# Pair features of a recommendation tower: sums in runs of four units instead of two

**Profile.** One profiled execution on the slowest core, in us unless ns is written; L12 is line 12 of the kernel. 1 busy time (PEld: TensorE's weight loads), 2 busy tenths in 40 slices (PEclk: granted clock), 3 DMA queues, 4 the chain that ended last, 5 costly groups with the idle time before them and its releaser, 6 DMA issues.

```text
span 1346.8 us, 15553 instructions
## 1 busy us (share of the span) xinstructions
PE 1271.9 (94%) x6232; PEld 438.3 (33%) x6232; DVE 908.3 (67%) x788; ACT 343.8 (26%) x505; POOL 690.8 (51%) x725
## 2 busy tenths in 40 slices
PE   0399999999999999999999999999999999999999
PEld 0133333333243333333333333333323333333333
DVE  0167878778516778877742787888861677888860
ACT  0342431222213333113032333302221333310101
POOL 7777677777715777777602676776610410100000
PEclk9899999999999999999999999999999999999999
DMA  4122557776205757777512665777610564677610
GB/s 151 27 74 59 129 134 165 165 164 154 68 20 122 155 134 165 168 160 162 134 33 53 141 152 132 169 173 169 152 51 17 114 137 110 148 154 167 141 32 0
DMA packets 49264, 160.10 MB, mean 119 GB/s; under 512 B 15717, under 2 KB 15717, under 8 KB 38953
## 3 DMA queue, kind: packets, MB, share of 16 engines
q0 software_dynamic: 31856, 103.86, 38.7%
q1 hardware_dynamic: 17328, 55.26, 12.4%
q10 hardware_dynamic: 8, 0.01, 0.0%
HBM read 76.22 MB, written 0.01 MB: 57 GB/s over the span
## 4 chain that ended last, share of the span: by engine, by line
PE 64%; POOL 23%; issue 7%; DMA 4%; DVE 1%; ACT 0%; DVEq 0%
PE t_ps L560 32%; POOL rows L369 21%; PE z_ps L586 17%; PE t_ps L599 6%; DMA first_half<-second_half 4%; PE t_ps L611 2%; POOL first_half L376 2%; PE x_ps L540 2%; PE t_ps L554 1%; PE t_ps L602 1%; PE t_ps L555 1%; PE t_ps L619 1%; PE t_ps L561 0%; DVE second_half L524 0%; DVE first_half L524 0%
## 5 line engine op out<-in xcount | busy, mean ns | idle before, releaser
L561 PE MATMUL t_ps<-q,w 64*128 64x512 f32 x1520 | 735.3, 612 | 0.0
L560 PE MATMUL t_ps<-q,w 64*128 64x512 f32 x1520 | 735.2, 612 | 0.1
L369 POOL DMA_INDIRECT rows<-tbl,ids_sb x640 | 613.3, 958 | 195.9 <-issue 194.0
L524 DVE TENSOR_TENSOR plain<-t_ps,q_half 128x1024 f32<-128x1024 f32 x384 | 450.6, 1218 | 125.6 <-PE t_ps L561 113.6
L560 PEld LDWEIGHTS t_ps<-q,w 64*128 64x128 f32 x1520 | 258.5, 186 | 424.6 <-issue 261.6
L376 POOL DMA_DIRECT2D first_half<-second_half x79 | 76.9, 974 | 395.8 <-DVE second_half L524 395.5
L524 DVE TENSOR_TENSOR first_half<-t_ps,q_half 128x1024 f32<-128x1024 f32 x168 | 205.2, 1221 | 104.1 <-PE t_ps L561 102.3
L524 DVE TENSOR_TENSOR second_half<-t_ps,q_half 128x1024 f32<-128x1024 f32 x168 | 204.3, 1216 | 87.4 <-PE t_ps L561 87.4
L561 PEld LDWEIGHTS t_ps<-q,w 64*128 64x128 f32 x1520 | 258.3, 186 | 0.0
L586 PE MATMUL z_ps<-plain,ones 128*32 128x512 f32 x1776 | 252.4, 601 | 2.9 <-ACT z L432 2.8
L401 ACT COPY q<-x_ps 128x512 f32<-128x512 f32 x80 | 46.9, 586 | 519.3 <-PE x_ps L540 519.2
(11 more groups left out here) (31 smaller groups left out, 255.1 us busy)
## 6 DMA issues: line engine op xcount, KB each, us to landing
first_half<-second_half POOLq DMA_DIRECT2D x79, 1024.0 KB
w<-w_steps SPq DMA_DIRECT2D x100, 512.0 KB
rows<-tbl,ids_sb POOLq DMA_INDIRECT x640
w_sb<-w SPq DMA_DIRECT2D x1, 1792.0 KB
w_sb<-w SPq DMA_DIRECT2D x1, 512.0 KB
ids_sb<-ids SPq DMA_DIRECT2D x1, 240.0 KB, 6.9
z_last<-dense_t SPq DMA_DIRECT2D x4, 32.0 KB, 3.3
ids_sb<-ids SPq DMA_DIRECT2D x1, 80.0 KB, 2.0
```

What stands on the lines that cost most here:

```text
L369: nc.gpsimd.indirect_dma_start(rows[:, s, t, h * E:(h + 1) * E], None, tables[2 * k + h], bass.IndirectOffsetOnAxis(idx, axis=0)).then_inc ...
L524: nc.vector.tensor_tensor(out, t_ps[:, SLOT_OF[c, n] % T_SLOTS, :, :], by, ALU.mult)\
L560: nc.tensor.matmul(out[:, 0, :], ws[0:64, 0:P], x[0:64], start=True, stop=True)
L561: last = nc.tensor.matmul(out[:, 1, :], ws[64:128, 0:P], x[64:128], start=True, stop=True)
```

**Timings so far.**

- median of 3 runs: 1349.62 us
- profiled execution, its time and its span: 1348.73 us, 1346.8 us
- granted TensorE clock, mean share: 0.995
- TensorE busy: 1271.9 us, 94%
- VectorE busy: 908.3 us, 67%
- GpSimd busy: 690.8 us, 51%
- ScalarE busy: 343.8 us, 26%
- chain that ended last: PE 64%, POOL 23%, issue 7%, DMA 4%

**Task.**

```python
e = jnp.stack([tbl_0[ids[:, 0]], ..., tbl_39[ids[:, 39]]], axis=1)   # 2048 x 40 fields x 64
p, q = e[:, rowidx], e[:, colidx]                # the 780 pairs i < j of fields
z = jnp.einsum('bie,fie,bif->bi', p, param, q)   # one number a pair: p . (param_pair q)
h = jnp.concatenate([z, dense_ctx], axis=1)      # 2048 x 796
h = jnp.maximum(h @ W_top1 + b_top1, 0.0)        # 512
h = jnp.maximum(h @ W_top2 + b_top2, 0.0)        # 256
y = h @ W_top3
```

**Modification.** Units are summed in groups of four, two steps after the group's end, in one run. A group's last two units of two steps (in the last groups its first two) are "added": each by a DMA of its own, and they are summed in the run of the group behind. So a run has 8 plain tiles of its own group and 4 added tiles of the group ahead, 12 in all. The added buffers hold 4 single units instead of 2 pairs of units. The sums wait tile by tile instead of once for the batch. In each group, the step five after its first is copied by ScalarE from PSUM to its product tile, which frees the slot; VectorE multiplies that tile in place two steps later. ScalarE's splitting of `q` into halves is moved to follow such copies.

```diff
-SUM_LAG, ADDED_LAG = 2, 10
...
+GROUP, LAG = 4, 2
+WHOLE = (NU - 5) // GROUP
+GROUPS = [list(range(GROUP * g, GROUP * g + GROUP)) for g in range(WHOLE)]
+GROUPS += [list(range(GROUP * WHOLE, NU - 3)), list(range(NU - 3, NU))]
...
+ADDED = []
+for _g, _units in enumerate(GROUPS):
+    _both = [u for u in _units if len(UNITS[u]) == 2]
+    _both = _both[-2:] if _g < WHOLE - 1 else _both[:2]
+    ADDED.append(_both if len(_both) == 2 and _g < WHOLE else [])
+DUE = [UNITS[units[-1]][-1] + 1 + LAG for units in GROUPS]
+SUMMED = [[u for u in GROUPS[g] if u not in ADDED[g]] + (ADDED[g - 1] if g else []) for g in range(NG)]
...
-PLAIN_SLOTS, ADDED_SLOTS = 7, 2
+PLAIN_SLOTS, ADDED_SLOTS = 7, 4
...
+def by_dma(c, u):
+    return u in ADDED[GROUP_OF[u]] and (c > 0 or STEPS[UNITS[u][0]][1] >= 5)
+def set_aside(c, n):
+    units = GROUPS[GROUP_OF[UNIT_OF[n]]]
+    return n == UNITS[units[0]][0] + 5 and n + 2 < NS and STEPS[n][0] == "half"
...
-            def add_halves(c, b):
-                s = ADDED_SLOT[c, b]
-                pool.wait_ge(product_ready, c * NS + UNITS[BATCHES[b][1][-1]][-1] + 1)
-                pool.dma_start(first_half[:, s, :, :, :], second_half[:, s, :, :, :], accum_op=ALU.add)\
+            def add_halves(c, u):
+                s = ADDED_SLOT[c, u]
+                pool.wait_ge(product_ready, unit_made(c, u))
+                pool.dma_start(first_half[:, s, :, :], second_half[:, s, :, :], accum_op=ALU.add)\
                     .then_inc(halves_added[s], 16)
...
             for c in range(CHUNKS):
                 for u in range(NU):
-                    if u == BATCHES[BATCH_OF[u]][1][-1] and by_dma(c, BATCH_OF[u]):
-                        add_halves(c, BATCH_OF[u])
+                    if by_dma(c, u):
+                        add_halves(c, u)
                     for row in LOOKUPS.get((c, u), []):
                         lookup(*row)
...
+            def copy_products(c, n):
+                if slot_free(c, n):
+                    act.wait_ge(summed, slot_free(c, n))
+                act.wait_ge(t_ready, c * NS + n + 1)
+                nc.scalar.copy(product_at(c, n), t_ps[:, SLOT_OF[c, n] % T_SLOTS, :, :]).then_inc(copied, 1)
...
-            def sum_features(c, b):
+            def sum_features(c, g):
...
+                    if h == 0 and by_dma(c, u):
+                        pe.wait_ge(halves_added[ADDED_SLOT[c, u]], 16 * ADDS[c, u])
+                    elif h == 0:
+                        pe.wait_ge(product_ready, MADE[c, UNITS[u][half]])
```

More of the change, by code:

```diff
@@ L34 @@
 OWN = [n for n, step in enumerate(STEPS) if step[0] == "own"]
-SUM_LAG, ADDED_LAG = 2, 10
[L41 to L61, removed]
+GROUP, LAG = 4, 2
+WHOLE = (NU - 5) // GROUP
+GROUPS = [list(range(GROUP * g, GROUP * g + GROUP)) for g in range(WHOLE)]
+GROUPS += [list(range(GROUP * WHOLE, NU - 3)), list(range(NU - 3, NU))]
+NG = len(GROUPS)
+GROUP_OF = [g for g, units in enumerate(GROUPS) for _ in units]
+ADDED = []
[5 more added lines that the diff above has]
+SUMMED = [[u for u in GROUPS[g] if u not in ADDED[g]] + (ADDED[g - 1] if g else []) for g in range(NG)]
+SUM_OF = {u: g for g, units in enumerate(SUMMED) for u in units}
 GRAN = 1024
@@ L87, in pairs_of, with place @@
     return [(2 * a + 2, 2 * a + 3), (2 * a, 2 * a + 1)]
-Z_PLACE, Z_ROWS, BLOCK_OF, OPENS, CLOSES = {}, {}, {}, {}, {}
+Z_PLACE, Z_ROWS, BLOCK_OF, OPENS, CLOSES = {}, {}, [], {}, {}
 def _z_places():
-    def rows(units, width):
-        out = [0] * 4
-        for u in units:
+    def place(blk, g, width):
+        for i, u in enumerate(SUMMED[g]):
             for h in range(2):
[L100 to L116, removed]
+                at = (blk, (2 * i + h) % width)
                 Z_PLACE[u, h] = at + (Z_ROWS.get(at, 0),)
                 Z_ROWS[at] = Z_ROWS.get(at, 0) + len(pairs_of(u, h))
-                OPENS.setdefault(at, b)
-                CLOSES[at] = b
+                OPENS.setdefault(at, g)
+                CLOSES[at] = g
+    blk, filled = 0, [0] * 4
+    for g in range(NG):
+        rows = [0] * 4
+        for i, u in enumerate(SUMMED[g]):
+            for h in range(2):
+                rows[(2 * i + h) % 4] += len(pairs_of(u, h))
+        if max(x + y for x, y in zip(filled, rows)) > 32:
+            blk, filled = blk + 1, [0] * 4
+        BLOCK_OF.append(blk)
+        filled = [x + y for x, y in zip(filled, rows)]
+    for g in range(NG):
+        place(BLOCK_OF[g], g, 3 if BLOCK_OF[g] == blk else 4)
     return blk + 1
@@ L125, with _dve_order, unit_made @@
 assert max(Z_ROWS.values()) <= 32
[L126 to L133, removed]
+FIRST_OF = [BLOCK_OF.index(blk) for blk in range(NZ)]
+LAST_OF = [NG - 1 - BLOCK_OF[::-1].index(blk) for blk in range(NZ)]
+def by_dma(c, u):
[3 more added lines that the diff above has]
+    return n == UNITS[units[0]][0] + 5 and n + 2 < NS and STEPS[n][0] == "half"
+DVE_ORDER, MADE, ASIDE = [], {}, {}
+def _dve_order():
+    for c in range(CHUNKS):
+        for n in range(NS):
+            if set_aside(c, n):
+                ASIDE[c, n] = len(ASIDE) + 1
+            else:
+                DVE_ORDER.append((c, n))
+            if n >= 2 and set_aside(c, n - 2):
+                DVE_ORDER.append((c, n - 2))
+    for i, key in enumerate(DVE_ORDER):
+        MADE[key] = i + 1
+_dve_order()
+def unit_made(c, u):
+    return max(MADE[c, n] for n in UNITS[u])
 PLAIN_SLOT, ADDED_SLOT, BEFORE, ADDS = {}, {}, {}, {}
@@ L143, in _product_slots @@
     for c in range(CHUNKS):
-        for b, (kind, units) in enumerate(BATCHES):
-            if kind == "added":
-                ADDED_SLOT[c, b] = len(added) % ADDED_SLOTS
+        for u in range(NU):
+            if u in ADDED[GROUP_OF[u]]:
+                ADDED_SLOT[c, u] = len(added) % ADDED_SLOTS
                 if len(added) >= ADDED_SLOTS:
[L148 to L151, removed]
+                    BEFORE[c, u] = added[-ADDED_SLOTS]
+                added.append((c, u))
+                adds[ADDED_SLOT[c, u]] += by_dma(c, u)
+                ADDS[c, u] = adds[ADDED_SLOT[c, u]]
                 continue
-            for n in range(UNITS[units[0]][0], UNITS[units[-1]][-1] + 1):
+            for n in UNITS[u]:
                 PLAIN_SLOT[c, n] = len(plain) % PLAIN_SLOTS
                 if len(plain) >= PLAIN_SLOTS:
-                    BEFORE[c, b, n] = plain[-PLAIN_SLOTS]
-                plain.append((c, b))
+                    BEFORE[c, u, n] = plain[-PLAIN_SLOTS]
+                plain.append((c, u))
 _product_slots()
@@ L164, in q_place, with aside_from @@
     return c % 2 * TWICE + k if k < TWICE else TWICE + k
+def aside_from(n):
+    return next(i for i in range(n, NS) if set_aside(0, i))
 TURNS, HALVES = {}, {}
+OWN_AT = [FIRST[1] + 2] + [aside_from(n) for n in (FIRST[3] + 2, FIRST[5] + 10, FIRST[7] + 2, FIRST[9] + 2)]
 def _turns():
@@ L188, in _turns @@
         if k % 2 == 1 and d > 0:
-            halve(0, n, d, 0)
+            halve(0, n if d < 6 else aside_from(n), d, 0)
     for c in range(1, CHUNKS):
@@ L193, in _turns @@
         for d in (1, 2):
-            halve(c - 1, 143 + 18 * d if c == 1 else 122 + 20 * d, d, c)
+            halve(c - 1, aside_from(146 + 18 * d if c == 1 else 122 + 20 * d), d, c)
         halve(c, 4, 3, c)
@@ L199, in _turns @@
             if k % 2 == 1:
-                halve(c, n + 2, k // 2, c)
+                halve(c, aside_from(n + 2), k // 2, c)
 _turns()
@@ L230, in _slots @@
 def _slots():
-    made = 0
     def take(key, table, freed):
@@ L246, in _slots @@
             if c < CHUNKS:
-                made += 1
-                take((c, n), SLOT_OF, ("product", made))
+                take((c, n), SLOT_OF, ("copy", ASIDE[c, n]) if set_aside(c, n) else ("product", MADE[c, n]))
 _slots()
@@ L277, in build @@
         plain = sb("plain", [P, PLAIN_SLOTS, 2, B])
-        first_half = sb("first_half", [P, ADDED_SLOTS, 2, 2, B])
-        second_half = sb("second_half", [P, ADDED_SLOTS, 2, 2, B])
+        first_half = sb("first_half", [P, ADDED_SLOTS, 2, B])
+        second_half = sb("second_half", [P, ADDED_SLOTS, 2, B])
         z = sb("z", [P, NZ - 1, B])
@@ L307, in build @@
         product_ready = sem("product_ready")
+        copied = sem("copied")
         halves_added = [sem(f"halves_added{s}") for s in range(ADDED_SLOTS)]
@@ L314, in build, with product_at, slot_free @@
         block = ctx.enter_context(nc.Block())
+        def product_at(c, n):
+            u = UNIT_OF[n]
+            if (c, u) in ADDED_SLOT:
+                return (first_half if n == UNITS[u][0] else second_half)[:, ADDED_SLOT[c, u], :, :]
+            return plain[:, PLAIN_SLOT[c, n], :, :]
+        def slot_free(c, n):
+            u = UNIT_OF[n]
+            if (c, u) in ADDED_SLOT:
+                pc, pu = BEFORE.get((c, u), (0, None))
+            else:
+                pc, pu = BEFORE.get((c, u, n), (0, None))
+            return 0 if pu is None else pc * NG + SUM_OF[pu] + 1
         def piece_bank(c, piece):
@@ L407, in lay_halves @@
```

(84 more changed lines are left out.)

**Predicted.** TensorE was taken to bound most of the time, with GpSimd's gapless DMA issues beside it during lookups. The chunk terms and 5 us off the ends gave 28 us more, less some slack: 1372 us, range 1312 to 1400.

**After the run.** The edit cost 5.8% of the run time.

The changed kernel takes 1429.51 us (1423.9 to 1429.69, four runs) against 1350.01 us: 1.0578 times as long, 95% interval 1.0551 to 1.0606. The profiled execution spans 1427.7 us against 1346.8, at a mean granted TensorE clock of 0.976 against 0.995.

What follows compares the result with a forecast made beforehand.

Steps and rivals of the forecast that it cites:

- an issue costs the same for half the bytes: In lookup stretches, 186 adds instead of 79 at unchanged issue cost: GpSimd's eight steps grow from 11.1 to about 12.5 us.
- Its size by chunk: 20 to 25 us more in each of the first two chunks, nothing in the third, 12 less in the fourth.
- the price of an issue: On GpSimd's stream, an add's issue takes 0.97 us and 0.3 us around it, as a lookup does.
- ScalarE's copy should keep the longer stretches of multiplies from stalling on VectorE: In the longer stretches of multiplies, ScalarE's copy was to prevent stalls on VectorE; no size of its own was given.
- The saving: On TensorE, about 104 fewer runs save 31 us and 112 fewer sum records 12 us: about 43 us of work.

**Why the prediction was right in its direction and too low.**

**The outcome and its main cause.** The kernel became 79 us slower (1350.0 to 1429.5); 1372 was forecast, with a range of 1312 to 1400. The change put more on GpSimd's stream of DMA issues, which already had long stretches without a gap in chunks 0 to 2: 187 adds instead of 79, and slower lookups (1012 ns on average instead of 958). And TensorE's sums came to wait for the adds behind it: 54.4 us of waits for added tiles instead of 12.5. Two parts did it, the split adds and ScalarE's copies, and they add up. With the two adds of a group issued as one the changed kernel took 1381.6 us, without ScalarE's copies 1392.3, with both edits 1345.8: 48 and 37 us apart, 84 together, which is all of the loss and 5 us more.

**Slower, because an issue costs the same for half the bytes: right.** The step said that about 186 adds instead of 79 would lengthen GpSimd's stretches of lookups past TensorE's pace, since half an add takes as long to issue. An add of 512 KB took 1011 ns, one of 1 MB 966. The Trainium skill, "Perfetto Trace Analysis", section "DMA Instruction — SWDGE (GPSIMD)", says that the profiler ends such an instruction when its descriptors are written and not when the data has moved; the trace agrees, with 1.01 us at the issue and 5.1 us (median) to the landing of the 512 KB.

**Its size by chunk: wrong for the third chunk.** Forecast were 20 to 25 us more in each of chunks 0 and 1, nothing in chunk 2, 12 us less in chunk 3 and 5 less at the ends; measured were 26.6, 34.9, 18.1 and 1.4 us more, and the last 36.0 us unchanged. Of this, joining the adds gave back 14.1, 19.4 and 16.1 us in chunks 0 to 2. The averages in tenths hid that chunk 2, too, has stretches in which issues follow each other without a gap: before the change GpSimd issued there for 224 of 318 us. Between lookups an add costs 1.03 us of start-to-start time net, not the 1.3 us that its length and a gap make; and TensorE loses 0.59 to 0.65 us for each microsecond more that GpSimd issues, in four pairs of kernels. So the price of an issue was put too high and the third chunk at nothing, and the two errors about cancel: 49.6 us for the three chunks against 40 to 50. That the sum of these terms came out near is luck.

**"ScalarE's copy should keep the longer stretches of multiplies from stalling on VectorE": the step that failed.** In each group ScalarE copies one step from PSUM to its product tile, which frees the slot. The forecast put this at no cost, and it cost 37 us. It does what was said: in the chunk nearly without lookups the multiplies take 188.8 us without the copies and 182.9 with them (176.8 before). But it costs in two places. First, VectorE then multiplies a copy in SBUF by a tile in SBUF, and lookups that overlap such a product took 1.23 us on average (93 of them) against 0.98 (547); 33 took over 1.2 us, up to 2.0, where none did before. That is 23 us of GpSimd's time beyond what the others took, in just the stream that sets the pace. The Trainium skill, "SBUF — State Buffer", section "Who interferes with whom", has it that a VectorE instruction with two SBUF inputs contends with a GpSimd instruction that reads SBUF, not with one that only writes it; the trace agrees as far as it goes: lookups take their row numbers from an SBUF tile and were held up, eight adds that met such products took 1.03 us against 1.01. With the adds joined, ScalarE made to copy as much for nobody, and VectorE reading PSUM throughout, the lookups stayed at 0.96 us. Second, ScalarE takes its work in order: the copy of step 18 waits for a multiply behind layer 3, and the release of layer 3's PSUM slot waits behind the copy, 4.4 us in each of three chunks. Idle copying alone took the 1345.8 us of the kernel with joined adds and no copies to 1366.9.

**The saving: right where it was counted, and gone elsewhere.** Fewer runs and fewer sum records were to save 43 us, 12 of them in the last chunk. There the runs did shrink by 9.2 us, but the multiplies grew by 6.1 and the transposes, with the wait for ScalarE, by 4.5, and the chunk came out 1.4 us longer. Without the copies the sums saved 10.4 us and the multiplies lost 12.0. The reason is VectorE's pace on three PSUM slots. In that chunk, without the copies, the first three of eight multiplying steps on end take 0.96, 0.86 and 0.86 us from start to start, but the fifth to the seventh take 1.13 us (medians), which is the time from one product of VectorE to its next. Stretches of four steps, the most common before, take 0.96, 0.86, 0.86 and 0.98 us: they end, and a run of sums or other work follows, before the slots run out. So the longer runs turn the time of the changes into stalls.

**What was left out: the clock.** A wait costs more than itself. After the waits of 600 to 612 us the clock was granted at 0.86 on average, where it was 1.00 from 575 to 585 us (busy time in windows of the kernel after: length, PE busy, clock, DMA share, GB/s):

```profile
575.00:585.00 10.00, 10.00 (x56) 1.00 0.82 180
600.00:612.00 12.00, 8.32 (x34) 0.86 0.58 117
```

Over the whole execution the trace has the clock at 1.2 instead of 2.4 GHz for 68 us, against 14 before; behind the first 90 us each fall begins within 1 us of the end of a wait of 2.3 to 4.4 us. At half pace these 54 us more lose up to 27 us of work, by estimate, a part of the 79 and not on top of it.

**How the 37 us of the copies divide.** The traces of the changed kernel with and without them, stretch by stretch of TensorE, differ by 41 us more in the sums, where the waits for added tiles lie (all but 1.2 us of it in the chunks with many lookups), 15 more in the transposes, where the waits for layer 3's slot lie, and 18 less in the multiplies, the gain that was hoped for. The idle copies, in the kernel with joined adds, lengthened the transposes by the same 15 us and the sums not at all. So the queue of ScalarE costs about 15 us; the sums' 41 less the multiplies' 18 leave 23, as much as GpSimd's issuing grew with the copies (23.6 us). That this part is the work of the held-up lookups alone is likely but not shown: no run had the products in SBUF without the copies. In chunk 3, with 16 lookups, the copies come out even: 309.4 us with them and 309.6 without.

**What to carry to other kernels.**

Before splitting a transfer, look at the engine that issues it: if its issues already follow each other without a gap, the number of issues counts before the bytes (512 KB took as long to issue here as 1 MB), and every queue behind it moves back. A copy that takes work off one engine also changes where the next one reads and what its in-order queue must wait for; look for the instruction behind it that others need, and for the engine that shares the new operand's path. A saving inside one engine's stretches should be set against the buffers that those stretches lean on: where three slots absorbed four steps, eight steps stall.

**What was not expected of the hardware.**

Two plain DMA issues of GpSimd in a row overlap, 0.59 us from start to start, while lookup to lookup takes 1.25 us and an add to the lookup behind it 1.33. An issue of 4 bytes a partition between lookups cost 0.59 us net (median) where one of 4 KB a partition cost 1.03. And VectorE's multiplication took as long with both inputs in SBUF as with one in PSUM (1217 and 1218 ns), though it held up GpSimd's lookups only in the first case: its own row in the profile shows nothing of it.
